# A mixture-of-heads step with its last values projected at the end, six product banks and a wait for each score bank

## Time and profile before

| what | value |
|---|---|
| median of three executions | 3999.27 us (3996.37 to 3999.38) |
| the profiled execution's own time | 3995.21 us |
| its span in the profile | 3993.3 us |
| busy TensorE / VectorE / ScalarE / GpSimd | 93% / 68% / 50% / 25% of the span |
| chain that ended last: TensorE / VectorE / ScalarE | 71% / 15% / 6% |

### The profile page before, as it was taken

One profiled execution on the slowest core, in us unless ns is written; L12 is line 12 of the kernel. 1 busy time (PEld: TensorE's weight loads), 2 busy tenths in 40 slices (PEclk: granted clock), 3 DMA queues, 4 the chain that ended last, 5 costly groups with the idle time before them and its releaser, 6 DMA issues.

```text
span 3993.3 us, 70116 instructions
## 1 busy us (share of the span) xinstructions
PE 3696.1 (93%) x22958; PEld 2284.3 (57%) x22958; DVE 2716.5 (68%) x8004; ACT 1980.0 (50%) x5746; POOL 1014.6 (25%) x1109
## 2 busy tenths in 40 slices
PE   7999899999999998999989988999999999999997
PEld 4644455556565664566656444566555556656664
DVE  4787767776767745775467886776777776467563
ACT  2822445555555542675437313555555565328653
POOL 0155323322323201101111462322332232011012
PEclk9999999999999999999989999999999999999998
DMA  3000000000000011010110000000000000100101
GB/s 118 6 18 1 15 11 18 25 18 25 1 35 8 2 34 74 2 70 31 48 61 19 1 1 18 8 19 25 18 25 18 25 1 23 57 30 2 65 16 51
DMA packets 37010, 103.88 MB, mean 26 GB/s; under 512 B 3504, under 2 KB 28592, under 8 KB 33200
## 3 DMA queue, kind: packets, MB, share of 16 engines
q1 hardware_dynamic: 34608, 95.20, 6.7%
q0 software_dynamic: 2048, 4.20, 0.3%
HBM read 90.35 MB, written 9.04 MB: 25 GB/s over the span
## 4 chain that ended last, share of the span: by engine, by line
PE 71%; DVE 15%; ACT 6%; issue 4%; POOL 2%; DMA 0%; another core or an unknown queue 0%; DVEq 0%; POOLq 0%; ACTq 0%; SPq 0%
PE ps_O L651 13%; PE ps_P L633 9%; PE ps_S L602 6%; PE ps_OUT L797 5%; PE ps_O L633 4%; PE ps_OUT L602 3%; ACT EX L734 3%; PE ps_P L1378 2%; PE ps_P L1670 2%; PE ps_S L1378 2%; PE ps_P L613 2%; PE ps_P L382 2%; PE ps_O L382 2%; PE ps_OUT L1161 1%; PE ps_T L602 1%
## 5 line engine op out<-in xcount | busy, mean ns | idle before, releaser
L651 PE MATMUL ps_O<-wide,V 128*64 128x256 f32 (+4 forms) x5152 | 597.4, 394 | 1.8 <-ACT wide L679 1.8
L734 ACT ACTIVATE EX<-NB,neg 128x154 f32<-128x154 f32 (+3 forms) x768 | 395.7, 521 | 114.1 <-DVE neg L762 114.1
L697 POOL COPY RX<-recips 128x256 f32<-128x256 f32 (+2 forms) x356 | 156.5, 440 | 1112.6 <-DVE recips L777 1103.8
L602 PE MATMUL ps_S<-KT,QT 64*128 64x154 f32 (+7 forms) x1936 | 372.7, 455 | 61.4 <-POOL QT L1683 25.4
L788 DVE TENSOR_TENSOR QT<-ps_O,RS 128x512 f32<-128x512 f32 x212 | 146.5, 691 | 385.1 <-PE ps_O L651 383.2
L681 DVE COPY wide<-ps_P 128x512 f32<-128x512 f32 (+4 forms) x528 | 339.4, 646 | 77.6 <-PE ps_P L633 74.2
L651 PEld LDWEIGHTS ps_O<-wide,V 128*64 128x64 f32 (+4 forms) x5152 | 267.0, 127 | 195.3 <-issue 111.3
L602 PE MATMUL ps_T<-KT,QT 64*128 64x154 f32 (+5 forms) x968 | 321.0, 434 | 6.2 <-ACT EX L734 3.4
L602 PE MATMUL ps_OUT<-KT,QT 64*128 64x154 f32 (+5 forms) x968 | 324.3, 433 | 0.1
L734 ACT ACTIVATE QT<-NB,neg 128x512 f32<-128x512 f32 (+2 forms) x512 | 318.7, 632 | 0.0
L633 PE MATMUL ps_P<-consts,EX 128*128 128x128 f32 (+1 forms) x1916 | 288.1, 286 | 27.2 <-ACT RS L688 13.2
(11 more groups left out here) (516 smaller groups left out, 8066.5 us busy)
## 6 DMA issues: line engine op xcount, KB each, us to landing
weights<-in_w_dram SPq DMA_DIRECT2D x10, 1664.0 KB, 7.0
weights<-in_w_dram SPq DMA_DIRECT2D x2, 6148.0 KB, 17.8
weights<-in_w5next_dram SPq DMA_DIRECT2D x6, 1664.0 KB, 6.9
weights<-in_w_dram SPq DMA_DIRECT2D x2, 4200.0 KB, 12.9
weights<-in_reltab_dram SPq DMA_DIRECT2D x2, 4096.0 KB, 13.3
weights<-in_w_dram SPq DMA_DIRECT2D x8, 640.0 KB, 3.8
weights<-in_w_dram SPq DMA_DIRECT2D x2, 2050.0 KB, 8.5
weights<-in_w_dram SPq DMA_DIRECT2D x2, 2048.0 KB, 8.1
```

What stands on the lines that cost most here:

```text
L602: ins = pe.matmul(S4[k][:, a * N:(a + 1) * N], QT[strip, c, qts[a] * P:(qts[a] + 1) * P], self.keys(c)[strip, 0:N], start=True, stop=True)
L651: ins = pe.matmul(O1[self.slot * j:self.slot * (j + 1), q0 * P:(q0 + self.nq) * P], self.value(c * self.hpc + j, kc), self.probs(rd, j)[:, ...
L697: pool.tensor_copy(RX[:, q0 * P:(q0 + self.nq) * P].rearrange("p (n s) -> p n s", s=self.slot), of.unsqueeze(2).broadcast_to([P, self.nq * ...
L734: ins = act.activation(ex[:, a * N:(a + 1) * N], src, ACT.Exp, bias=neg[:, at:at + 1], scale=-1.0 if self.added else 1.0, accum_out=sums[: ...
```

```diff
-    def pe(self, pe, r, ready=(), ..., fill_at=1):
+    def pe(self, pe, r, ready=(), ..., fill_at=1, held=()):
...
+                                    if held and rd == 0:
+                                        pe.wait_ge(*held[k])
...
-            G = NT * 3
+            GROUPS = [(t, m) for t in range(2) for m in range(3)] + [(2, 0), (2, 1), (3, 0), (3, 1), (2, 2), (3, 2)]
+            G = len(GROUPS)
...
-                self.HOLD = [ps["P0"], ps["P1"], ps["S0"], ps["S1"]]
+                self.HOLD = [ps["P0"], ps["P1"], ps["S0"], ps["S1"], TB, OUT]
...
-                        if n == 4:
-                            idle(pe, TB, 3)
-                        if n >= 4:
-                            pe.wait_ge(r.part_used, n - 3)
-                        pe.matmul(HOLD[n % 4][:, :], L.XT[:, t * P:(t + 1) * P], ws[:, :, e, :],
+                        if n == 5:
+                            pe.wait_ge(r.early, 1)
+                        if n == 6:
+                            idle(pe, XB, 2)
+                        if n >= 6:
+                            pe.wait_ge(r.part_used, n - 5)
+                        pe.matmul(HOLD[n % 6][:, :], L.XT[:, t * P:(t + 1) * P], ws[:, :, e, :],
                                   start=True, stop=True).then_inc(r.part, 1)
                         n += 1
-                        if e == 2 and g >= 2 and (g - 2) % 3 < 2:
+                        if e == 2 and g >= 2 and self.GROUPS[g - 2][1] < 2:
                             self.turn(pe, g - 2)
-                idle(pe, TB)
-                self.turn(pe, G - 2)
                 pe.wait_ge(r.attnT_sb, 2 * NT)
-                pe.wait_ge(r.part_used, 5 * G)
...
-                self.att.pe(pe, r, [(r.ready, G)], beside)
+                self.att.pe(pe, r, (), beside, valued=[(r.ready, G)],
+                            held=[(r.part_used, 5 * G - n) for n in (3, 2, 0, 1)])
...
             def pick_beside(self, dve, i):
+                if i == 0:
+                    dve.wait_ge(self.r.part_used, 5 * self.G)
+                    self.finish(dve, self.G - 1)
...
-                dve.wait_ge(r.part_used, 5 * G)
-                self.finish(dve, G - 1)
                 self.att.dve(dve, r, None, lambda i: self.pick_beside(dve, i))
```

More of the change, by code:

```diff
@@ L583, in evacuated, with pe @@
                              "G": self.g_done, "F": self.f_done}[e], n)
-            def pe(self, pe, r, ready=(), beside=None, wo=None, fill=None, valued=(), late=None, fill_at=1):
+            def pe(self, pe, r, ready=(), beside=None, wo=None, fill=None, valued=(), late=None, fill_at=1, held=()):
                 nb = len(self.banks)
@@ L1287, in __init__ @@
                 self.gated = wide[:, 960:1280].rearrange("p (t n) -> p t n", t=NT)
-                self.prods = [[wide[:, 1280 + 512 * e:1792 + 512 * e] for e in range(E)],
-                              [EX[:, e, :] for e in range(4)] + [RS[:, 0, :]]]
+                self.prods = [[EX[:, e, :] for e in range(4)] + [RS[:, 0, :]],
+                              [wide[:, 1280 + 512 * e:1792 + 512 * e] for e in range(E)]]
                 self.att = Attention(self.H, self.DH, SEQ, keys=lambda c: KT[:, c, :], banks=PP, split="ADAD")
@@ L1328, in turn @@
                 r = self.r
-                t, m = g // 3, g % 3
+                t, m = self.GROUPS[g]
                 k_ = 2 * t + m
@@ L1370, in pe @@
                 for g in range(G):
-                    t = g // 3
-                    ws = self.wsrc[g % 3].rearrange("p (h e d) -> p h e d", h=self.H, e=E)
+                    t, m = self.GROUPS[g]
+                    ws = self.wsrc[m].rearrange("p (h e d) -> p h e d", h=self.H, e=E)
                     for e in range(E):
-                        if n == 4:
-                            idle(pe, TB, 3)
-                        if n >= 4:
-                            pe.wait_ge(r.part_used, n - 3)
-                        pe.matmul(HOLD[n % 4][:, :], L.XT[:, t * P:(t + 1) * P], ws[:, :, e, :],
+                        if n == 5:
[5 more added lines that the diff above has]
+                        pe.matmul(HOLD[n % 6][:, :], L.XT[:, t * P:(t + 1) * P], ws[:, :, e, :],
                                   start=True, stop=True).then_inc(r.part, 1)
                         n += 1
-                        if e == 2 and g >= 2 and (g - 2) % 3 < 2:
+                        if e == 2 and g >= 2 and self.GROUPS[g - 2][1] < 2:
                             self.turn(pe, g - 2)
-                idle(pe, TB)
-                self.turn(pe, G - 2)
                 pe.wait_ge(r.attnT_sb, 2 * NT)
-                pe.wait_ge(r.part_used, 5 * G)
                 def beside(i):
@@ L1488, in dve @@
                 for g in range(G):
-                    t = g // 3
-                    gate = gated[:, t, 40:80] if g % 3 == 0 else gated[:, t, 0:40]
+                    t, m = self.GROUPS[g]
+                    gate = gated[:, t, 40:80] if m == 0 else gated[:, t, 0:40]
                     gate = gate.rearrange("p (h e) -> p h e", e=E)
@@ L1496, in dve @@
                         dve.tensor_tensor(self.prods[g % 2][e].rearrange("p (h d) -> p h d", h=H),
-                                          self.HOLD[n % 4][:, :].rearrange("p (h d) -> p h d", h=H),
+                                          self.HOLD[n % 6][:, :].rearrange("p (h d) -> p h d", h=H),
                                           gate[:, :, e].unsqueeze(2).broadcast_to([P, H, self.DH]),
```

## The result

| | before | after |
|---|---|---|
| median of seven executions each | 3998.94 us (3993.22 to 4000.49) | 3984.83 us (3976.35 to 3988.36) |
| ratio | | 0.9958, 95% interval 0.9947 to 0.997 |
| span of the profiled execution | 3993.3 us | 3982.7 us |

The kernel became faster. The medians differ by 14.1 us; the ratio of 0.9958 on 3999.27 us makes 16.8 us, with an interval of about 12 to 21 us. The forecast was 11 us.

A forecast was written before the change was run, and what follows sets the result against it. The prediction took the product loop as held by VectorE and GpSimd at 4.63 us a group; 2.57 + 0.5, about 3 us an execution, 12 for four, less 1 for the moved finish, gave 11 us, to 3988 us, range 3983 to 3993.5.

The forecast's parts named there:

- The joint: Between product loop and attention: turn, copy and scores of the last keys hide under the last values' products, saving 2.57 us.
- The loop: Product loop: two more banks gain 0 to 1 us, likeliest 0.5, as VectorE and GpSimd keep their 4.63 us period.
- The moved finish: Last finish behind four maxima: its roughly 0.7 us should hide under TensorE's second scores; 1 us taken off in all.
- The way to no gain: Second round of maxima: VectorE late, TensorE waits, time stays about 3997 us; chance of a result within 0.2% 0.21.

## Why the prediction found the cause and made the gain too small

**The main cause.** The kernel went from 3998.94 to 3984.83 us, ratio 0.9958 (0.9947 to 0.997, 16.8 us on the time before), because attention begins 3.6 to 3.9 us earlier in each of the four executions of the step, 15.3 us in sum, counted from the first product of the gates to VectorE's first maximum of the scores. Of the 3.89 us in the first, 2.63 come from the joint between products and attention and 1.26 from a shorter product loop. The joint needs two parts of the change together: with the groups tile by tile again only 5.2 us of gain were left (ratio 0.9987), and with the last values finished ahead of the first maxima again only 10.4 us (ratio 0.9974). The loop is the ring's: with four banks again 10.4 us were left (ratio 0.9974). These losses overlap and are not to be added. About 1.2 us of the 15.3 are given back behind the first maximum, by the last `finish` at its new place.

**The joint, forecast 2.57 us, measured 2.63: right, with one count wrong.** The prediction said that turn, copy and scores of the last keys would hide under the products of the last values, and that VectorE would go from its last but one finish, the addition that completes a group, into the maxima. It does: the scores begin 0.72 us before that finish does, and with the old order VectorE waits 3.50 us for them again. The prediction had the last keys finished two groups, 9.3 us, earlier; in the new order they are one group earlier, tenth instead of eleventh of twelve. In the first execution their finish ends 56.74 us behind the first product of the gates where it was 62.63, 5.9 us earlier, of which 1.26 are the loop's. That was still enough: their copy is done at 266.14, before the last product, and the scores begin at 267.15.

**The loop, forecast 0 to 1 us and likeliest 0.5, measured 1.26: this is the term that was mis-sized.** The prediction took the period of 4.63 us a group, read late in the loop, as fixed by VectorE and GpSimd, and concluded that two more banks could not shorten it much. That period holds only from the point where VectorE has had to wait for TensorE. The rows of VectorE at that point of the first execution, in the kernel before and then in the kernel after:

```profile
225.75 0.69 DVE L1496 TENSOR_TENSOR wide<-ps_P,wide 128x512 f32<-128x512 f32 x1 [0.61 <-PE ps_P L1378]
...
227.22 1.67 DVE L1443 TENSOR_TENSOR NB<-EX,RS 128x512 f32<-128x512 f32 x1
```

```profile
242.84 0.69 DVE L1502 TENSOR_TENSOR EX<-ps_S,wide 128x512 f32<-128x512 f32 x1 [0.61 <-PE ps_S L1383]
...
244.31 1.67 DVE L1446 TENSOR_TENSOR V<-wide 128x512 f32<-128x512 f32 x1
```

With four banks VectorE waits 0.61 us for a product in the third group, its next finish takes 1.67 us, and from there GpSimd's groups start 4.62 to 4.63 us apart, with a wait of 0.27 us for VectorE in each. With six banks two more products lie ready at the start, and the same wait and the same finish come in the seventh group, four groups later. Until then GpSimd adds without its wait, and the second to the sixth group start 4.31 to 4.32 us apart. Four periods shorter by 0.31 us make 1.24 of the 1.26 us. With four banks, and all else changed, the wait of 0.61 us was back in the third group and the first maximum came 1.26 us later. Over four executions the banks give 4.8 us where 2 were counted. The fast stretch ends because TensorE is slower than it: from 223.30 to 237.05 it makes 15 products and two turns without standing, 4.58 us a group, so the lead shrinks group by group until VectorE waits.

**The moved finish, forecast as a loss of 1 us in all: about 1.2 us.** The prediction saw rightly that GpSimd's sums would be done by then. But the finish of 0.68 us stands on VectorE between the maxima of rounds 0 and 1, and it puts round 1 off by 0.59 us in every execution. The first maxima of the two rounds in the fourth execution, in the kernel before and then, with the finish between them, in the kernel after:

```profile
2387.72 1.29 DVE L766 TENSOR_REDUCE neg<-ps_S 128x1 f32<-128x512 f32 x2 [0.64 <-PE ps_S L602]
...
2392.80 1.28 DVE L766 TENSOR_REDUCE neg<-ps_S 128x1 f32<-128x512 f32 x2
```

```profile
2377.24 1.27 DVE L768 TENSOR_REDUCE neg<-ps_S 128x1 f32<-128x512 f32 x2
...
2379.64 0.68 DVE L1446 TENSOR_TENSOR V<-wide 128x512 f32<-128x512 f32 x1
...
2382.91 1.28 DVE L768 TENSOR_REDUCE neg<-ps_S 128x1 f32<-128x512 f32 x2
```

In the first and third execution this is made up further on: the first product with the values stands 12.62 us behind the first maximum, as before (12.64 and 12.63). In the fourth it stands at 15.23 where it was 14.63; with the last values finished ahead of the first maxima again it was 14.64, and with one wait for all products, which leaves the moved finish in place, 15.25. In the second it is 15.73 and was 15.10, also 0.6 more, though there the clock fell in both kernels. What the prediction did not count is the price of leaving the finish where it was: VectorE waits 1.22 us for GpSimd's last sum and then works 0.69 us, and the maxima came 1.93 us later in each execution.

**The waits of the single banks.** The prediction counted on the banks being free in time and gave these waits no term of their own. One wait for all 60 products in their place moved the first maximum by 0.20 us and left the ratio at 0.996 (0.9945 to 0.9975). This part of the change is worth about 0.8 us over the four first maxima, and nothing that the times can show.

**The way to no gain**, VectorE late for the second round of maxima and TensorE waiting there for most of what it won, came about in small: it is the 0.6 us in two of four executions, against 3.9 us won in each of them.

## What to carry to other kernels

Read a loop's period at its start as well as in its middle: two engines that wait for each other have one period when the third feeds them late and a shorter one when a few items lie ready, and a deeper ring pays for as long as that lead lasts. At a joint between two stages, put last the work whose result the next stage needs last, and then look what else stands in the queue of the engine that goes first: an operation that waits for a third engine there can cost more than its own time. Where it goes instead it can still cost that time, so look at what comes next on its engine there too. A finer wait is worth only as much as the engine that reads the result is early.

## What the runs showed of the hardware

TensorE's clock fell at the joint in some executions and not in others with much the same gap. In the second execution of the kernel after, TensorE stood 1.44 us for the first exponentials; from 411 to 417 us the clock granted was 0.50, the level of 1.2 GHz. The windows of that stretch (the columns are span, then busy time of PE, PEld, DVE, ACT and POOL, granted clock, DMA share and GB/s):

```profile
407.00:409.00 2.00, 0.66 (x2) 0.29 (x2) 2.00 (x4) 1.49 (x5) 0.99 (x1) 1.00 0.00 0
409.00:411.00 2.00, 2.00 (x7) 1.09 (x6) 1.89 (x6) 1.29 (x4) 0.00 (x0) 0.84 0.00 0
411.00:413.00 2.00, 2.00 (x6) 0.66 (x4) 1.86 (x10) 0.00 (x0) 0.36 (x1) 0.50 0.00 0
...
417.00:419.00 2.00, 2.00 (x12) 0.97 (x9) 1.93 (x6) 0.25 (x2) 0.00 (x0) 0.96 0.00 0
```

In the first execution the same gap of 1.44 us brought no fall: the clock was 1.00 throughout the joint. Which gap brings the fall stays open; no run isolated it. The Trainium skill says in "TensorE: Matmul & The Clock Gate", under "Part 1: The HAM clock gate", that the gate which follows TensorE's activity has just two states, half and full rate; the trace agrees, with 0.50 and 1.00 in whole stretches and other figures only where a stretch holds both.

What a fall costs depends on the work that it meets. In the second execution the first product with the values stood 15.73 us behind the first maximum; with one wait for all products in place of the single ones, where the clock was 1.00 over that stretch, it stood at 15.25, so the fall took about 0.5 us. In the first execution the clock was 0.50 from 332 to 335 us, while TensorE ran fillers ahead of the output products, and from the first product with the values to the last with the output weights it took 63.37 us. In the third it was 0.50 from 2309 to 2311 us, on the output products themselves, which came 0.21 us apart instead of 0.11, and the same way took 65.04 us. So of 3.61 us won at the first product with the values in the third execution 1.96 were left at the end.

The same addition of two 128x512 tiles in SBUF takes VectorE 0.68 us when GpSimd is at rest (at 271.43 in the kernel after), and 1.55 us when GpSimd adds beside it (at 268.96 in the kernel before). The Trainium skill says in "SBUF — State Buffer", under "SBUF: two separate sides", that a VectorE operation with two SBUF inputs and a GpSimd operation that reads SBUF exclude each other on a shared pair of ports for a whole instruction. The trace agrees: in the kernel after, 40 of the 48 finishes begin while a GpSimd addition runs, take 0.82 to 1.67 us, and each ends 0.55 us after that addition does, however early it began. The next addition, begun while the finish runs, takes 1.52 to 1.54 us instead of 1.27 in all but one of the 40. Where the finish begins first, at 239.58, it takes 0.68 us and the addition 1.78. A finish that takes 1.67 us is thus one that just missed the end of an addition.
